# State-space layer on eight cores: the two halves of x in the opening, step sizes ahead of tile 0

## Chip, cores and metric

One Trainium2 chip, all 8 cores, one launch. The metric is the device time in microseconds of the slowest core; three runs are given, and one profiled execution. Engines are named as in the profile: PE is TensorE, DVE VectorE, ACT ScalarE, POOL GpSimd, SP the queue that issues loads.

## What is computed

x (1024 rows of 512, float32) is normalised row by row. From it a Mamba-2 layer with 128 heads of 64 channels, 8 groups, chunks of 128 rows and a causal convolution of 4 taps, times the silu of a feed-forward branch, plus x:

```python
xn = _layernorm(x, axis=-1)
s = _L0_attn_ref(xn, ...)
g = _silu(_L0_ffn_ref(xn, W_gate, W_up, W_down))
x = x + s * g
# in _L0_attn_ref
proj = jnp.einsum('bsd,ed->bse', x, in_proj_w)        # gate, hBC, dt
hBC = jax.nn.silu(conv(hBC, 4 taps))                  # hs, B, C
dt = jnp.clip(jax.nn.softplus(dt + dt_bias), 0, 100)  # the step sizes
A_cum = jnp.cumsum(dt * A)                            # decays between and within chunks
Y = Y_diag + Y_off + hs * D
out = grouped_rms(Y * silu(gate)) * norm_w @ out_proj_w
```

## The kernel before

Core c computes chunk c of the output, 128 rows, and for it needs the rows ahead of it. It gets a window of 1024 rows that ends with its own chunk (`x`, ST = 8 tiles of 128 rows, zeros in front), so every core does the same work. There is no exchange between cores.

**Precision.** Every product is done in three passes: x and each weight tile (128 x 512) are split in a high part (`xn_hi`, `w_hi`, a copy to fp32r by ACT) and a low part (`xn_lo` by DVE, `w_lo` by POOL, the original less the high one), and PE sums low x high, high x low and high x high. A window product over 1024 columns is 24 matmuls of 512 columns.

**The stream of weights.** `STREAM` lists all weight tiles in order of use; SP loads them in pairs of 512 KB (`load_weights`) into three pair buffers (`raw`), each load waiting until the low parts of the pair three before are made. ACT (`split_high`) and POOL (`split_low`) turn each tile into a slot of a ring of 9. `slot_weights(s)` gives the tiles of slot s.

**Slots.** The main loop runs over 72 slots. In slot s PE makes tile s of the channels (`window_product` into `proj[s % 2]`), turns tile s-2 back (`turn_tile` into `flip`) and does the jobs of the slot (`do_job`): pieces of the gate, output, feed-forward (`ffg`, `ffu`) and C products into `bank[0]` and `bank[1]`. ACT begins the convolution of the tile (`first_tap`, L560), DVE adds three more taps (`later_taps`, L925), ACT takes the Tanh, DVE makes the silu (L934), DVE weighs the turned tile with `fac` (L825).

**The opening.** The order of every engine is written out by hand; each executes its list in order and waits on semaphores. SP and ACT each issue four of the eight loads of x (x0, x2, x4, x6 on SP's queue, x1, x3, x5, x7 on ACT's), SP then weight pair 0, the parameters, and the other pairs. DVE takes the statistics of x0 to x3 (L732, L735), then of x4 to x7; POOL makes `rstd` of each half with a power (L409); ACT normalises x0 to x2 (`BY_ACT` = 3, centred L526, scaled L530), DVE the other five (L745). PE turns all eight (L1046, four transposes each) into eight PSUM banks named by `x_bank`; ACT copies each to `xn_hi` (L535), DVE subtracts to `xn_lo` (L750). Then PE makes tile 0 and the `dt` product (`step_terms`), does job ffg 0 while ACT copies the `dt` product to `e_z` (L645), and turns that to rows (L1097), which sets `dt_mm` to 2.

**The step sizes.** DVE adds the bias (L765), ACT takes Abs and Exp (L545, L547), DVE adds one (L769) and forms the error term (L771), ACT takes Ln and Exp (L551, L553; Ln needs another function table, and Tanh afterwards the first again), DVE ends with five passes, the last of which writes `adt` (L784). In slot 2, behind tile 2, PE sums `adt` over rows and chunks (`steps_behind`, L1106 to L1112, the last part from sums that POOL makes, L488), ACT takes the exponentials, and PE goes on to the first product on turned data (L1204). In slot 3 DVE makes `fac` from them (L792).

In slot 1 the tiles are `in` 1, four of `ffu` 0 and `c` 0; in slot 2 `in` 2 alone.

Of the kernel before, what the change touches and what calls it, by code (L numbers as in the profile page):

```python
# [60 lines left out]
BY_ACT = 3  # L61
# [61 lines left out]
def slot_weights(s):  # L123

    w = [("in", s)]
    if s == 0:
        w.append(("dt",))
# [51 lines left out]
def build_program():  # L179
# [15 lines left out]
    with ExitStack() as ctx:  # L195
# [169 lines left out]
        def _(sp):  # L365
            for z in range(0, ST, 2):
                sp.dma_start(x_rows[z], x[z * P:(z + 1) * P, :]).then_inc(x_in[z], 16)
# [11 lines left out]

            load_weights(0)  # L380
            sp.dma_start(rows[:, :, :].rearrange("p a h -> p (a h)"),
# [15 lines left out]
        def _(pool):  # L397
# [8 lines left out]
            for n2 in range(2):  # L406
# [15 lines left out]
            split_lows(slot_weights(0))  # L422
# [48 lines left out]
            for s in range(TILES):  # L471
# [11 lines left out]
                if s == SUMS - 1:  # L483
                    pool.wait_ge(pro_dve, 8)
# [24 lines left out]
        def _(act):  # L509
# [23 lines left out]
            for z in range(ST):  # L533
                act.wait_ge(x_t, z + 1)
                act.activation(xn_hi[:, :, z * P:(z + 1) * P], x_bank(z).rearrange("p (k e) -> p k e", k=KT),  # L535
                               ACT.Copy).then_inc(xh, 1)
# [189 lines left out]
        def _(dve):  # L726

            for n2 in range(2):
                zs = slice(n2 * ST // 2, (n2 + 1) * ST // 2)
                for z in range(zs.start, zs.stop):  # L730
                    dve.wait_ge(x_in[z], 16)
                    dve.bn_stats(st6[:, z, :], x_rows[z]).then_inc(bn, 1)  # L732
                for z in range(zs.start, zs.stop):
# [3 lines left out]
                dve.tensor_scalar(var[:, zs], mv[:, zs, 1:2].rearrange("p t a -> p (t a)"), EPS, None, ALU.add).then_inc(var_eps, 1)  # L737
                if n2 == 0:
                    dve.tensor_scalar(neg_mean[:, :], mv[:, 0:BY_ACT, 0:1].rearrange("p t a -> p (t a)"), -1.0, None,
                                      ALU.mult).then_inc(mean_set, 1)  # L740
            dve.wait_ge(powed, 1)
            for z in range(BY_ACT, ST):
                if z == ST // 2:
                    dve.wait_ge(powed, 2)
                dve.tensor_scalar(x_rows[z], x_rows[z], mv[:, z, 0:1], rstd[:, z:z + 1],  # L745
                                  ALU.subtract, ALU.mult).then_inc(normed, 1)
            for z in range(ST):
                dve.wait_ge(xh, z + 1)
                cols = slice(z * P, (z + 1) * P)
                dve.tensor_tensor(xn_lo[:, :, cols], x_bank(z).rearrange("p (k e) -> p k e", k=KT),  # L750
                                  xn_hi[:, :, cols].bitcast(F32), ALU.subtract).then_inc(xl, 1)
# [10 lines left out]
            def step_sizes():  # L762
# [4 lines left out]
                read_job(0, 1)  # L767
# [269 lines left out]
        def _(pe):  # L1037
# [169 lines left out]
            for s in range(TILES):  # L1207
# [4 lines left out]
                if s == 0:  # L1212
                    step_terms()
# [88 lines left out]
```

## Time and profile before

| | us |
|---|---|
| median of 3 runs | 757.33 (755.31 to 759.8) |
| profiled execution, device time | 755.44 |
| its longest span (core 7) | 753.4 |
| spans of the eight cores | 749.0 to 753.4 |
| PE busy on core 7 | 723.9 (96%) |
| DVE, POOL, ACT busy | 631.4, 562.3, 456.6 |

The span goes from a core's first to its last instruction; the device time of the same execution is 2.0 us longer. Core 7 is the slowest and is meant where no core is named. Line numbers are those of the kernel before. A timeline row reads: start, length, engine, line, operation, tile written <- tiles read, shape, count; in brackets how long the engine idled before, and what ended that. A row of several instructions gives the length from the start of the first to the end of the last.

### The profile page before, as it was taken

The page shows a single profiled execution, that of the slowest core. Times are in us where ns is not written, and L with a number is a line of the kernel's source. Part 1 is how long each engine was busy: PE and PEld are TensorE (multiplying, and loading weights), DVE is VectorE, ACT ScalarE, POOL GpSimd, SP SyncE. Part 2 cuts the span into 40 slices and gives each one's busy share as a digit, 9 for nine tenths or more (in the row PEclk, how much of TensorE's full clock was granted, in tenths as well). Part 3 has the DMA queues.
Part 4 walks back from the last instruction along what each step waited for, and adds up shares of the span by engine and source line. Part 5 has one row for each costly group of instructions (what it writes and reads, how often), then busy time and mean ns, then how long its engine had stood idle before and what let it go on. Part 6 is the DMA issues. An engine that isn't in the chain of part 4 may idle for free.

```text
span 753.4 us, 12981 instructions; the slowest of 8 cores (749.0 to 753.4 us)
## 1 busy us (share of the span) xinstructions
PE 723.9 (96%) x3680; PEld 603.6 (80%) x3680; DVE 631.4 (84%) x713; ACT 456.6 (61%) x704; POOL 562.3 (75%) x385
## 2 busy tenths in 40 slices
PE   2989899999999999999999999999999999999987
PEld 2867788788888888888888888888888888888762
DVE  4688988898898888888898888888898898888863
ACT  4575757476746676476646676467656675567620
POOL 2565687468983899668984899668984899668940
PEclk9999999999999999999999999999999999999998
DMA  7225432312330233222330244122330244122233
GB/s 217 86 84 192 125 107 82 114 57 86 102 151 29 84 113 142 83 60 83 111 140 29 85 120 149 69 75 80 98 140 29 84 137 153 47 85 85 87 109 140
DMA packets 21093, 76.31 MB, mean 101 GB/s; under 512 B 2720, under 2 KB 3104, under 8 KB 20000
## 3 DMA queue, kind: packets, MB, share of 16 engines
q1 hardware_dynamic: 19152, 65.98, 26.8%
q10 hardware_dynamic: 1872, 9.50, 3.3%
q8 instruction: 32, 0.52, 0.3%
q14 instruction: 37, 0.30, 0.1%
HBM read 75.15 MB, written 0.33 MB: 100 GB/s over the span
## 4 chain that ended last, share of the span: by engine, by line
PE 83%; DVE 5%; issue 3%; DMA 3%; POOL 2%; ACT 2%; ACTq 0%; DVEq 0%; POOLq 0%; SPq 0%
PE proj L1082 47%; PE bank L1062 10%; PE bank L1150 10%; PE flip L1202 7%; PE bank L1158 3%; DMA raw<-weights 2%; PE flip L1204 2%; POOL w_lo L414 2%; DMA x_dt<-x 2%; DVE u L925 1%; PE bank L1082 1%; PE proj L1175 1%; PE bank L1163 1%; ACT w_hi L515 1%; DVE fac L792 1%
## 5 line engine op out<-in xcount | busy, mean ns | idle before, releaser
L414 POOL TENSOR_TENSOR w_lo<-raw,w_hi 128x512 fp32r<-128x512 f32 x219 | 321.9, 1499 | 52.1 <-ACT w_hi L515 52.1
L925 DVE SCALAR_TENSOR_TENSOR u<-proj,cv,u 128x1021 f32<-128x1021 f32 (+2 forms) x216 | 276.0, 1278 | 18.8 <-ACT u L560 3.8
L450 POOL TENSOR_TENSOR xw_lo<-xw,xw_hi 128x896 fp32r<-128x896 f32 x63 | 134.0, 2128 | 85.5 <-ACT xw_hi L622 85.5
L1082 PE MATMUL proj<-xn_hi,w_lo 128*128 128x512 f32 x584 | 159.8, 395 | 3.4 <-DVE u L925 1.7
L1082 PE MATMUL proj<-xn_hi,w_hi 128*128 128x512 f32 x584 | 156.6, 390 | 0.0
L1082 PE MATMUL proj<-xn_lo,w_hi 128*128 128x512 f32 x584 | 156.6, 390 | 0.0
L515 ACT ACTIVATE w_hi<-raw 128x512 fp32r<-128x512 f32 x225 | 127.7, 623 | 41.9 <-DMA raw<-weights 39.5
L629 ACT ACTIVATE th<-u 128x1024 f32<-128x1024 f32 x72 | 76.2, 1058 | 112.0 <-DVE u L925 112.0
L934 DVE SCALAR_TENSOR_TENSOR u<-th,u 128x1024 f32<-128x1024 f32 x72 | 129.0, 1792 | 5.6 <-ACT th L629 5.4
L1082 PEld LDWEIGHTS proj<-xn_lo,w_hi 128*128 128x128 f32 x584 | 109.6, 188 | 23.4
L1082 PEld LDWEIGHTS proj<-xn_hi,w_hi 128*128 128x128 f32 x584 | 109.6, 188 | 23.1
L1082 PEld LDWEIGHTS proj<-xn_hi,w_lo 128*128 128x128 f32 x584 | 106.9, 188 | 25.2 <-issue 4.8
L825 DVE TENSOR_TENSOR xw<-flip,fac 128x896 f32<-128x896 f32 x64 | 69.5, 1087 | 35.0 <-PE flip L1202 34.6
L560 ACT ACTIVATE u<-proj,cv 128x1024 f32<-128x1024 f32 x72 | 86.5, 1201 | 6.5 <-PE flip L1202 4.4
L622 ACT ACTIVATE xw_hi<-xw 128x896 fp32r<-128x896 f32 x64 | 60.9, 952 | 31.6 <-PE bank L1150 19.5
L1202 PEld LDWEIGHTS flip<-ident,u 128*128 128x128 f32 x512 | 59.6, 140 | 10.5 <-issue 2.4
L1202 PE MATMUL flip<-ident,u 128*128 128x128 f32 x512 | 66.4, 272 | 1.5 <-DVE skip L832 1.5
L460 POOL TENSOR_TENSOR mix<-seg,cb 128x512 f32<-128x512 f32 x32 | 43.7, 1367 | 0.0
L608 ACT ACTIVATE seg<-cum_rows,cum_col 128x128 f32<-128x128 f32 x128 | 40.7, 389 | 0.0
L1062 PE MATMUL bank<-w_hi,xn_lo 128*128 128x512 f32 (+1 forms) x88 | 35.7, 406 | 0.3 <-POOL w_lo L414 0.3
L1062 PE MATMUL bank<-w_hi,xn_hi 128*128 128x512 f32 (+1 forms) x88 | 33.9, 386 | 0.0
L1062 PE MATMUL bank<-w_lo,xn_hi 128*128 128x512 f32 (+1 forms) x88 | 33.9, 385 | 0.0
(174 smaller groups left out, 834.6 us busy)
## 6 DMA issues: line engine op xcount, KB each, us to landing
raw<-weights SPq DMA_DIRECT2D x122, 512.0 KB, 3.6
cum_rows<-cum_heads ACTq DMA_DIRECT2D x8, 1024.0 KB, 7.2
u<-x SPq DMA_DIRECT2D x2, 256.0 KB, 5.3
u<-x ACTq DMA_DIRECT2D x2, 256.0 KB, 5.7
th<-x SPq DMA_DIRECT2D x1, 256.0 KB, 8.0
th<-x ACTq DMA_DIRECT2D x1, 256.0 KB, 8.6
x_dt<-x SPq DMA_DIRECT2D x1, 256.0 KB, 9.2
x_dt<-x ACTq DMA_DIRECT2D x1, 256.0 KB, 11.3
```

The source lines that it names most:

```text
L414: pool.tensor_tensor(w_lo[:, j % RING, :], raw[:, j % (2 * RAW_PAIRS), :], w_hi[:, j % RING, :].bitcast(F32), ALU.subtract).then_inc(lo_po ...
L450: pool.tensor_tensor(xw_lo[:, :, c:c + P], xw[:, t % 2, :].rearrange("p (z c) -> p z c", c=P), xw_hi[:, :, c:c + P].bitcast(F32), ALU.subt ...
L515: act.activation(w_hi[:, j % RING, :], raw_tile(j), ACT.Copy).then_inc(hi_set, 1)
L560: act.activation(u[n % 2][:, :], proj[n % 2][:, :], ACT.Identity, bias=cv[:, 5 * n + 4:5 * n + 5], scale=cv[:, 5 * n + 3:5 * n + 4]).then_ ...
L629: act.activation(th[:, :], u[n % 2][:, :], ACT.Tanh).then_inc(tanhed, 1)
L825: dve.tensor_tensor(two_heads(xw[:, t % 2, :]), two_heads(flip[:, 0:OWN]), fac[:, 0:PRE, 2 * t:2 * t + 2].unsqueeze(3).to_broadcast([P, PR ...
L925: dve.scalar_tensor_tensor(out=u[n % 2][:, back:S], in0=proj[n % 2][:, 0:S - back], scalar=cv[:, 5 * n + j:5 * n + j + 1], in1=u[n % 2][:, ...
L934: dve.scalar_tensor_tensor(out=u[n % 2][:, :], in0=th[:, :], scalar=1.0, in1=u[n % 2][:, :], op0=ALU.add, op1=ALU.mult).then_inc(silued, 1)
L1062: last = mm(dst, a, b[:, 0:dst.shape[-1]], start=(i == 0 and j == 0), stop=(i == len(ws) - 1 and j == 2))
L1082: last = mm(d, a[:, k, :], v[:, k, cols], start=(j == 0 and k == 0), stop=(j == 2 and k == KT - 1))
L1150: last = mm(dst[:, :], a[:, g % 2, z, :], v[:, z, :], start=(j == 0 and z == 0), stop=(j == 2 and z == PRE - 1))
L1202: last = pe.transpose(chunk(flip, z), chunk(u[n % 2], z), ident[:, :])
```

## The change

- The weight stream of slot 0 begins with `dt`, then `in` 0, then ffg 0. SP issues pair 0 between x2 and x4.
- ACT normalises x0 alone, DVE x1 to x7.
- DVE: statistics of x0 to x3, their variances, statistics of x4; then x1 to x3 are normalised; statistics of x5, x6; `xn_lo` of x0, x1; statistics of x7 and the variances of the second half; `xn_lo` of x2, x3; then x4 to x7 are normalised, and their `xn_lo` made.
- POOL: `rstd` of the first half, the low parts of `dt` and `in` 0, `rstd` of the second half, the other low parts.
- ACT: `xn_hi` of x0 to x3, high parts of `in` 0 and two ffg tiles, `xn_hi` of x4 to x7, the other two.
- PE (`opening`): turns x0 to x3, makes the first half (512 columns) of `dt` and of `in` 0, turns x4 to x7, makes the second halves, turns the step terms, and then does job ffg 0. The banks of x0, x1 and of x2, x3 are exchanged.
- The step sizes: one is added by ACT as an Identity pass, not by DVE; DVE does `later_taps` of tile 0 between the bias and the error term. ACT splits two tiles of slot 1 ahead of `first_tap` of tile 0, two behind the exponentials, and the last two and that of slot 2 behind the logarithms (before: one, then five ahead of the step sizes, and that of slot 2 between Exp and Ln).

```diff
-BY_ACT = 3
+BY_ACT = 1
...
-    w = [("in", s)]
-    if s == 0:
-        w.append(("dt",))
+    w = [("in", s)] if s else [("dt",), ("in", 0)]
...
-            return (halves(proj[0], 0), halves(proj[0], 1), halves(proj[1], 0), halves(proj[1], 1), halves(flip, 0),
+            return (halves(proj[1], 0), halves(proj[1], 1), halves(proj[0], 0), halves(proj[0], 1), halves(flip, 0),
...
+            load_x(range(0, ST // 2, 2))
             load_weights(0)
+            load_x(range(ST // 2, ST, 2))
...
-            for n2 in range(2):
+            def powers(n2):
...
-            split_lows(slot_weights(0))
+            powers(0)
+            split_lows(slot_weights(0)[:2])
+            powers(1)
+            split_lows(slot_weights(0)[2:])
...
+            x_high(range(ST // 2))
+            for j in first_slot[1:4]:
+                split_high(j)
+            x_high(range(ST // 2, ST))
+            for j in first_slot[4:]:
+                split_high(j)
...
-            for j in first_slot[1:]:
-                split_high(j)
-
-            def step_sizes():
+
+            def exponentials():
 
                 act.wait_ge(pro_dve, 1)
                 act.activation(e_z, z_dt, ACT.Abs).then_inc(pro_act, 1)
                 act.wait_ge(pro_act, 2)
                 act.activation(e_z, e_z, ACT.Exp, scale=-1.0).then_inc(pro_act, 1)
-                for w in slot_weights(2):
-                    split_high(POS[w])
-                act.wait_ge(pro_dve, 2)
+                act.wait_ge(pro_act, 3)
+                act.activation(u_z, e_z, ACT.Identity, bias=1.0).then_inc(pro_act, 1)
+
+            def logarithms():
+
+                act.wait_ge(pro_act, 4)
                 act.activation(dt, u_z, ACT.Ln).then_inc(pro_act, 1)
-                act.wait_ge(pro_act, 4)
+                act.wait_ge(pro_act, 5)
                 act.activation(inv, dt, ACT.Exp, scale=-1.0).then_inc(pro_act, 1)
 
...
             for s in range(TILES):
                 if s == 0:
 
+                    act.wait_ge(dt_mm, 1)
+                    act.activation(e_z, proj[1][:, :], ACT.Copy).then_inc(dt_out, 1)
+                    second_slot = [POS[w] for w in slot_weights(1)]
+                    for j in second_slot[:2]:
+                        split_high(j)
                     act.wait_ge(params, 4)
                     first_tap(0)
-                    split_high(POS[("in", 1)])
-                    act.wait_ge(dt_mm, 1)
-                    act.activation(e_z, proj[1][:, :], ACT.Copy).then_inc(dt_out, 1)
+                    exponentials()
+                    for j in second_slot[2:4]:
+                        split_high(j)
                     read_job(0, 1)
-                    for w in slot_weights(1)[1:]:
+                    logarithms()
+                    for j in second_slot[4:]:
+                        split_high(j)
+                    for w in slot_weights(2):
                         split_high(POS[w])
-                    step_sizes()
...
+            statistics(range(half))
+            variances(range(half))
+            dve.tensor_scalar(neg_mean[:, :], mv[:, 0:BY_ACT, 0:1].rearrange("p t a -> p (t a)"), -1.0, None,
+                              ALU.mult).then_inc(mean_set, 1)
+            statistics(range(half, half + 1))
             dve.wait_ge(powed, 1)
+            normalise(range(BY_ACT, half))
+            statistics(range(half + 1, ST - 1))
+            x_low(range(2))
+            statistics(range(ST - 1, ST))
+            variances(range(half, ST))
+            x_low(range(2, half))
+            dve.wait_ge(powed, 2)
+            normalise(range(half, ST))
+            x_low(range(half, ST))
 
...
-                read_job(0, 1)
-                dve.wait_ge(pro_act, 3)
-                dve.tensor_scalar(u_z, e_z, 1.0, None, ALU.add).then_inc(pro_dve, 1)
-                dve.wait_ge(pro_dve, 2)
+                later_taps(1)
+                dve.wait_ge(pro_act, 4)
                 dve.scalar_tensor_tensor(out=e_z, in0=u_z, scalar=-1.0, in1=e_z, op0=ALU.add,
                                          op1=ALU.subtract).then_inc(pro_dve, 1)
-                dve.wait_ge(pro_act, 4)
+                read_job(0, 1)
+                dve.wait_ge(pro_act, 5)
                 dve.scalar_tensor_tensor(out=z_dt, in0=z_dt, scalar=0.0, in1=dt, op0=ALU.max, op1=ALU.add).then_inc(pro_dve, 1)
-                dve.wait_ge(pro_act, 5)
-                dve.wait_ge(pro_dve, 3)
+                dve.wait_ge(pro_act, 6)
+                dve.wait_ge(pro_dve, 2)
                 dve.tensor_tensor(e_z, e_z, inv, ALU.mult).then_inc(pro_dve, 1)
+                dve.wait_ge(pro_dve, 4)
+                dve.tensor_tensor(z_dt, z_dt, e_z, ALU.subtract).then_inc(pro_dve, 1)
                 dve.wait_ge(pro_dve, 5)
-                dve.tensor_tensor(z_dt, z_dt, e_z, ALU.subtract).then_inc(pro_dve, 1)
+                dve.tensor_scalar(dt, z_dt, 0.0, DT_MAX, ALU.max, ALU.min).then_inc(pro_dve, 1)
                 dve.wait_ge(pro_dve, 6)
-                dve.tensor_scalar(dt, z_dt, 0.0, DT_MAX, ALU.max, ALU.min).then_inc(pro_dve, 1)
-                dve.wait_ge(pro_dve, 7)
 
...
+            def half_product(w, n2, d):
+
+                hi, lo = (t.rearrange("p (k e) -> p k e", k=KT) for t in weight_ready(w))
+                pe.wait_ge(xh, ST // 2 * (n2 + 1))
+                for j, (a, v) in enumerate(((lo, xn_hi), (hi, xn_hi), (hi, xn_lo))):
+                    if j == 2:
+                        pe.wait_ge(xl, ST // 2 * (n2 + 1))
+                    for k in range(KT):
+                        last = mm(d, a[:, k, :], v[:, k, n2 * 512:(n2 + 1) * 512], start=(j == 0 and k == 0),
+                                  stop=(j == 2 and k == KT - 1))
+                return last
+
+            def opening():
+
+                half = ST // 2
+                turn_x(range(half))
+                pe.wait_ge(xl, 1)
+                half_product(("dt",), 0, halves(proj[1], 0))
+                half_product(("in", 0), 0, halves(proj[0], 0))
+                turn_x(range(half, ST))
+                half_product(("dt",), 1, halves(proj[1], 1)).then_inc(dt_mm, 1)
+                half_product(("in", 0), 1, halves(proj[0], 1)).then_inc(proj_mm, 1)
                 pe.wait_ge(dt_out, 1)
                 for z in range(ST):
                     last = pe.transpose(chunk(flip, z), chunk(e_z, z), ident[:, :])
                 last.then_inc(dt_mm, 1)
+                do_job(0, 0)
 
...
             for s in range(TILES):
-
-                passed(pe, taps, 3 * (s - 1))
-                last = window_product(("in", s), [slice(0, 512), slice(512, S)], [halves(proj[s % 2], n2) for n2 in range(2)])
-                last.then_inc(proj_mm, 1)
                 if s == 0:
-                    step_terms()
+                    opening()
+                else:
+
+                    passed(pe, taps, 3 * (s - 1))
+                    last = window_product(("in", s), [slice(0, 512), slice(512, S)],
+                                          [halves(proj[s % 2], n2) for n2 in range(2)])
+                    last.then_inc(proj_mm, 1)
```

## Rows read from the trace of the kernel before

**Rows 1.** Spans and clock of the cores, the view of all cores.

```profile
core 6: 749.0 us, clock 1.000
core 7: 753.4 us, clock 0.997
```

**Rows 2.** Busy by stage, core 7: stage, length, PE, PEld, DVE, ACT, POOL, clock, DMA, GB/s.

```profile
12.40:21.40 9.00, 7.13 (x33) 6.41 (x33) 6.45 (x16) 5.35 (x10) 2.44 (x2) 1.00 0.46 161
200.00:700.00 500.00, 500.00 (x2603) 424.43 (x2602) 435.64 (x474) 315.65 (x485) 405.26 (x267) 1.00 0.28 94
```

**Rows 3.** Timeline of core 6: start us, length us, engine, line, operation.

```profile
54.58 2.02 PE L1204 MATMUL flip<-c_t,u 128*128 128x128 f32 x16 [0.82 <-ACT e_cum L573]
```

**Rows 4.** Timeline of core 7: issues of loads, first weight split.

```profile
2.43 0.60 SPq L367 DMA_DIRECT2D x_dt<-x  x1
...
14.75 0.63 ACT L515 ACTIVATE w_hi<-raw 128x512 fp32r<-128x512 f32 x1 [1.24 <-DMA raw<-weights]
```

**Rows 5.** DMA issues of core 7, 0 to 16 us: size, median us to landing.

```profile
x_dt<-x SPq DMA_DIRECT2D x1, 256.0 KB, 9.2
```

**Rows 6.** Timeline of core 7, the opening, all engines.

```profile
8.91 0.37 DVE L735 BATCH_NORM_AGGREGATE mv<-st 128x2 f32<-128x6 f32 x4
...
9.70 1.02 POOL L409 TENSOR_TENSOR rstd<-var,power 128x4 f32<-128x4 f32 x1 [7.89 <-DVE var L737]
...
9.72 1.95 ACT L526 ACTIVATE u<-u,neg_mean 128x512 f32<-128x512 f32 x3 [5.04 <-DVE neg_mean L739]
...
10.11 1.28 DVE L732 BATCH_NORM_STATS2 st<-th 128x6 f32<-128x512 f32 x2 [0.48 <-DMA th<-x]
...
15.29 2.27 ACT L535 ACTIVATE xn_hi<-proj 128x512 fp32r<-128x512 f32 x4
...
16.46 1.26 POOL L414 TENSOR_TENSOR w_lo<-raw,w_hi 128x512 fp32r<-128x512 f32 x1
...
16.60 1.86 DVE L745 TENSOR_SCALAR th<-th,mv,rstd 128x512 f32<-128x512 f32 x2 [0.98 <-POOL rstd L409]
...
18.39 0.99 DVE L745 TENSOR_SCALAR x_dt<-x_dt,mv,rstd 128x512 f32<-128x512 f32 x2
...
19.30 2.47 DVE L750 TENSOR_TENSOR xn_lo<-proj,xn_hi 128x512 fp32r<-128x512 f32 x4
...
21.39 1.17 PE L1082 MATMUL proj<-xn_hi,w_lo 128*128 128x512 f32 x4
```

**Rows 7.** Line L1046: ns min/median/max, first and last start us.

```profile
L1046 PE MATMUL flip<-ident,th x8: 421/421/445, 18.2 to 19.7; 128*128 128x128 f32 x8
```

**Rows 8.** Line L1097, the same shape later.

```profile
L1097 PE MATMUL flip<-ident,ff_h x8: 271/272/273, 35.1 to 35.9; 128*128 128x128 f32 x8
```

**Rows 9.** Timeline of core 7, step sizes.

```profile
28.52 4.05 DVE L925 SCALAR_TENSOR_TENSOR u<-proj,cv,u 128x1021 f32<-128x1021 f32 x3 [2.00 <-ACT u L560]
...
35.11 1.03 PE L1097 MATMUL flip<-ident,ff_h 128*128 128x128 f32 x8
...
36.26 1.23 DVE L765 TENSOR_TENSOR mix<-flip,rows 128x1024 f32<-128x1024 f32 x1 [3.68 <-PE flip L1097]
...
36.63 8.99 POOL L414 TENSOR_TENSOR w_lo<-raw,w_hi 128x512 fp32r<-128x512 f32 x6 [4.62 <-ACT w_hi L515]
...
39.61 1.06 ACT L547 ACTIVATE ff_h<-ff_h 128x1024 f32<-128x1024 f32 x1
...
42.36 1.28 ACT L551 ACT_TABLE_LOAD   x1
...
51.44 1.74 PE L1106 MATMUL flip<-xw,later 128*128 128x512 f32 x4
...
55.28 0.46 PE L1111 MATMUL flip<-mix,ones 128*128 128x128 f32 x2 [1.87 <-POOL mix L488]
...
57.86 2.02 PE L1204 MATMUL flip<-c_t,u 128*128 128x128 f32 x16 [0.82 <-ACT e_cum L573]
...
61.23 1.09 DVE L813 TENSOR_TENSOR cb_lo<-flip,cb_hi 128x896 fp32r<-128x896 f32 x1 [2.12 <-ACT cb_hi L666]
```

More of the change, by code:

```diff
@@ L365, in _, with load_x @@
         def _(sp):
-            for z in range(0, ST, 2):
-                sp.dma_start(x_rows[z], x[z * P:(z + 1) * P, :]).then_inc(x_in[z], 16)
+            def load_x(zs):
+                for z in zs:
+                    sp.dma_start(x_rows[z], x[z * P:(z + 1) * P, :]).then_inc(x_in[z], 16)
             def load_weights(q):
@@ L483, in _ @@
                 if s == SUMS - 1:
-                    pool.wait_ge(pro_dve, 8)
+                    pool.wait_ge(pro_dve, 7)
                     for z in range(PRE - 3, -1, -1):
@@ L726, in _, with statistics, variances @@
         def _(dve):
-            for n2 in range(2):
-                zs = slice(n2 * ST // 2, (n2 + 1) * ST // 2)
-                for z in range(zs.start, zs.stop):
+            half = ST // 2
+            def statistics(zs):
+                for z in zs:
                     dve.wait_ge(x_in[z], 16)
                     dve.bn_stats(st6[:, z, :], x_rows[z]).then_inc(bn, 1)
-                for z in range(zs.start, zs.stop):
+            def variances(zs):
+                for z in zs:
                     dve.wait_ge(bn, z + 1)
@@ L736, in _ @@
                 dve.wait_ge(stat, zs.stop)
[L737 to L740, printed above, removed]
-            dve.wait_ge(powed, 1)
[L742 to L751, printed above, removed]
+                dve.tensor_scalar(var[:, zs.start:zs.stop], mv[:, zs.start:zs.stop, 1:2].rearrange("p t a -> p (t a)"), EPS,
+                                  None, ALU.add).then_inc(var_eps, 1)
@@ new lines, in normalise, with x_low @@
+            def normalise(zs):
+                for z in zs:
+                    dve.tensor_scalar(x_rows[z], x_rows[z], mv[:, z, 0:1], rstd[:, z:z + 1],
+                                      ALU.subtract, ALU.mult).then_inc(normed, 1)
+            def x_low(zs):
+                for z in zs:
+                    dve.wait_ge(xh, z + 1)
+                    cols = slice(z * P, (z + 1) * P)
+                    dve.tensor_tensor(xn_lo[:, :, cols], x_bank(z).rearrange("p (k e) -> p k e", k=KT),
+                                      xn_hi[:, :, cols].bitcast(F32), ALU.subtract).then_inc(xl, 1)
@@ L1039, in _, with turn_x @@
             pe.wait_ge(consts, 1)
-            for z in range(ST):
-                if z < BY_ACT:
-                    pe.wait_ge(scaled, z + 1)
-                else:
-                    pe.wait_ge(normed, z + 1 - BY_ACT)
-                for k in range(KT):
-                    last = pe.transpose(x_bank(z)[:, k * P:(k + 1) * P], x_rows[z][:, k * P:(k + 1) * P], ident[:, :])
-                last.then_inc(x_t, 1)
+            def turn_x(zs):
+                for z in zs:
+                    if z < BY_ACT:
+                        pe.wait_ge(scaled, z + 1)
+                    else:
+                        pe.wait_ge(normed, z + 1 - BY_ACT)
+                    for k in range(KT):
+                        last = pe.transpose(x_bank(z)[:, k * P:(k + 1) * P], x_rows[z][:, k * P:(k + 1) * P], ident[:, :])
+                    last.then_inc(x_t, 1)
             def weight_ready(w):
@@ L1070, in window_product @@
                 for n2, (d, cols) in enumerate(zip(dst, parts_of_window)):
-                    passes = [(lo, xn_hi), (hi, xn_lo), (hi, xn_hi)]
-                    if w == ("in", 0):
-                        passes = [(lo, xn_hi), (hi, xn_hi), (hi, xn_lo)]
-                    for j, (a, v) in enumerate(passes):
-                        if w == ("in", 0) and j != 1:
-                            pe.wait_ge(xl if j else xh, ST // 2 * (n2 + 1))
-                        if w == ("in", 0) and j == 0:
-                            pe.wait_ge(xl, n2 + 1)
+                    for j, (a, v) in enumerate([(lo, xn_hi), (hi, xn_lo), (hi, xn_hi)]):
                         for k in range(KT):
```

18 lines of the change are left out of this document (9 added, 9 removed).

## The prediction

> **What bounds the kernel now.** I read the cores first: their spans differ by 4.4 us, and core 7 is the slowest [rows 1]. Then the busy time by stage: from 200 to 700 us TensorE is busy in all 500 of 500 us [rows 2], so nothing there can take in a late start, and nothing there is touched by this change. Then the opening of two cores: tile 0's product on turned data (L1204) starts at 54.58 us on core 6 and at 57.86 us on core 7 [rows 3, 9]; from there to the end it is 694.4 and 695.5 us. A delay of the opening is therefore paid one to one at the end, and I only have to move that one start, which I call T. On core 7 T is 57.86. Behind T, VectorE stands idle 2.12 us for `cb_hi`, which is copied from what that product writes [rows 9], so work that VectorE finishes earlier ahead of T does not move what follows T.
>
> TensorE takes its first full product at 21.39 [rows 6] and from there works without a break to 35.11, the transposes of the step sizes [rows 6, 9]: 60 matmuls in 13.72 us, 0.229 us each (12 are 2.7 us, a window product of 24 is 5.5 us). It then runs to 51.44 with hardly a gap, and idles 1.87 us ahead of L1111 and 0.82 us ahead of T [rows 9]. So what the change can win is: an earlier first product, and those 1.87 us.
>
> **The order of the loads.** Weight pair 0 (512 KB) is put ahead of x4 and x6 on SP's queue. Before, x6 lands at 2.43 + 9.2 = 11.6 [rows 4, 5] and the pair at 14.7, where ScalarE's first split starts [rows 4]: 3.1 us for 512 KB, 1.55 for each 256 KB. In the new order the pair takes x6's place, 11.6; x4 comes 1.55 later, 13.2; x6 at 14.7. Before, x4 landed at 10.1, where its statistics begin [rows 6]. This is the step that speaks most against the change: VectorE does `statistics(4)` ahead of the normalising of x1 to x3, so three x tiles of the first half now wait behind a tile of the second. The bounds of x4's landing are 10.1 (no loss) and 14.7 (last on its queue); I take 13.2. The small parameter loads behind move nowhere, since the bytes ahead of them are the same.
>
> **The first half.** x4's statistics end at 13.85 (two take 1.28); x1, x2, x3 are normalised at 0.5 us each (two take 0.99, [rows 6]), so the first goes to TensorE at 14.4. The share of ScalarE (x0 alone, 1.3 us instead of 3.9, three passes being 1.95) and its split of `dt`, which waits for the pair at 11.6 and has the copies to `xn_hi` queued behind it, are done by 12.4, ahead of x1's turn, and cost nothing; were the pair as late as before, 14.7, all copies would wait for it. The 12 transposes take 0.21 us each (eight start between 18.2 and 19.7, [rows 7]), up to 17.1; the copy to `xn_hi` is 0.57 (four in 2.27) and starts 0.25 later: 18.0. The first product starts at 18.1, against 21.39: 3.3 us earlier, with `w_lo` of `dt` made meanwhile.
> Its third pass wants x_low(3). VectorE reaches it as follows: x3 normalised 15.4, two statistics 16.7, two `xn_lo` of 0.62 (four in 2.47) 17.9, statistics(7) 18.6, variances 0.7 (from 8.91 to GpSimd's start at 9.70, [rows 6]) 19.3, two more `xn_lo` 20.5. The first two passes end at 19.9, so TensorE waits 0.6. `dt` ends at 21.5 and tile 0 at 24.2.
>
> **The turn of the second half.** GpSimd makes `rstd` of the second half only behind the low parts of `dt` and tile 0, and ScalarE splits tile 0 only behind `xn_hi` of x3: high part 18.7, low part 1.26 later, 20.1, `rstd` (1.02 to 1.2) 21.3. VectorE's normalising then meets GpSimd's next two low parts. Before, the first of two such passes ended 1.4 us after its start, behind a `w_lo` of 16.46 to 17.72, and both took 1.86, where two without company took 0.99 [rows 6]. I take two of the four so: x4 22.8, x5 24.2, x6 24.7, x7 25.2. TensorE, free at 24.2, turns them at 0.45 us each and ScalarE copies them at 0.57: `xn_hi` of x7 is there at 27.1. TensorE stands about 1.1 us. Second halves of `dt` and tile 0: 5.5. The transposes of the step sizes start at X = 32.6, against 35.11, but 12 matmuls of job ffg (2.7 us) are moved behind them: tile 1's product starts at 36.1, against 35.9. The 3.3 us are gone: 0.6 and 1.1 of waits, and 1.8 of turning the second half, which lay ahead of the first product before. ScalarE's copy of the step terms (1.06, [rows 9]) lies beside tile 0's second half (2.7); without that cover it would cost 1.1.
>
> The SBUF page of the Trainium skill, "Who interferes with whom", makes the port pair of VectorE and GpSimd an exclusive lock on which the second comer stands for the whole instruction; the 1.4 us row is one case of it, and by the rule all four passes could stand, a rival below.
>
> **The step sizes (from X).** TensorE needs 0.8 for eight transposes, 2.7 for the job, 5.5 for tile 1, 2.1 for three tiles of job ffu (nine matmuls): it wants the fourth at X + 11.1. ScalarE now splits this fourth tile, `c` and tile 2 behind the logarithms; before, four tiles of the job and `c` were split ahead of the step sizes. Its chain: VectorE's add starts 1.15 behind X and takes 1.23 [rows 9], X + 2.5; Abs, Exp and the new Identity of 1.06 + 0.08 each [rows 9], X + 5.9 (Identity replaces VectorE's pass, price zero since VectorE waits for it either way); two splits of 0.6, X + 7.1; Tanh 0.6; table load 1.28, X + 9.0; Ln and Exp, X + 11.3; the split, X + 11.9; GpSimd's low part 1.3 to 1.5 (six in 8.99 beside VectorE, [rows 9]): X + 13.2 to 13.4. TensorE waits 2.2 us there and 0.6 for `c` (bounds together: 0 if the splits came in time, 3.2 with 1.5 us a piece). `c` itself, 12 matmuls 132 wide, is between 1.2 (at a transpose's pace) and 2.7; I take 1.6. Tile 2 starts at X + 16.3 and ends at X + 21.8. VectorE's three taps of tile 0 (4.05, [rows 9]) now stand between the add and the next step: they end at X + 6.5, 0.6 behind the Identity, and Ln, X + 10.1, is later anyway. Behind Ln come five passes of VectorE at about 1.25, X + 16.4. Before, TensorE took this result at 51.44 and the sums over it from GpSimd at 55.28 [rows 9], 3.8 later: now X + 20.2, ahead of TensorE. So the 1.87 are won. What is left up to T is 57.86 - 51.44 - 1.9 = 4.5: T = X + 26.3 = 58.9, 1.0 us later than before.
>
> **The clock.** The granted clock reads 1.00 in the opening as in the steady stage [rows 2], yet the 128x128 transposes take 421 ns there and 272 later [rows 7, 8], and start 0.21 us apart against 0.11: they run as at the lower level, 1.2 GHz, after TensorE had been idle, and the full products from 21.39 on run at 2.4. In the new kernel full products come at 18.1, where the transposes of before were still slow. Each 512-wide matmul at the lower level costs 0.2 more. Bounds: none, and 24 of them, 4.8 less the wait of 0.6. I take 0.4 us, the price of two behind the wait, since the low end is nearer to the row of 21.39.
> "TensorE: Matmul & The Clock Gate" of the Trainium skill, "What's actually happening", says that throttled is the default and activity releases it; by this rule the earlier products may well start slow, which is rival C.
>
> **Sum.** +1.0 + 0.4 = +1.4 us on the profiled execution, 755.4: 756.8. The median of the runs shown is 1.9 above that execution. I carry 1.2 of it, since a late x7, which makes core 7 the last now, matters less in the new order: 758.0.
>
> **Rivals.**
> (B) x4 is not late, or the splits of slot 1 come in time: with x4 at 10.1 the normalising is set by `rstd` at 10.7, X is 2.1 earlier, T 56.8, 1.1 earlier than before; with half of the 2.8 us wait gone too, 2.5 earlier. That is 754.5 to 756. For it: x5 and x7 share the engines with x4; against: the 3.1 us between x6 and the pair [rows 4, 5]. It decides from x4 landing before 12.1.
> (C) The lower clock lasts through both half products: 4.2 us more at X, T = 63.1, 762. For it: transposes were still slow at 19.7 [rows 7]. Against: the products of before were fast from the first on [rows 6, 9]. It decides if over 16 of them come slow.
> (D) All four normalising passes stand behind GpSimd: 4 x 1.75 from 21.3, x7 at 28.3 instead of 25.2 and 2.7 behind TensorE's need, 760.7. The rows show one that stood for certain; there are two low parts ready to meet, not four.
> (E) What makes the slow core slow in other runs is the last x alone: the new kernel misses all 1.9 us of it, 756.8.
>
> **Numbers.** Forecast 0.50, B 0.22, C 0.13, D 0.07, E 0.08. The likeliest one's own range is 756 to 760. Half a per cent is 3.8 us, about what a measurement of this kernel can tell from no change. Faster by more needs B in full and a calm run (the three differ by 4.5 us): 0.12. Slower by more is C and the ends of D and of the forecast: 0.18. The rest, 0.70, is within. Range 754 to 762.
>
> **What would show it.** x4's statistics starting past 12.5, with VectorE idle ahead of them; first full product at 18 to 18.5; GpSimd's second `rstd` past 20; the step transposes at 32 to 33.5; TensorE waiting near X + 11 for a `w_lo` released by ScalarE's split; no wait for the sums of the steps; T near 59. Wrong it would be if T came below 57, or if the stage behind T changed its length by over 1 us.

## The result, and the profile after

The changed kernel takes 762.03 us (median) against 756.61; the ratio is 1.0069, 95% interval 1.0048 to 1.0090: some 5 us slower (3.6 to 6.8). The forecast was 758.0, with 1.4 us more on the profiled execution and a range of 754 to 762; the median lies at the upper end of that range. The median of the kernel before differs from one set of experiments to the next, because disturbed runs are in it and not in the ratios; so the ratios are what is compared. The profiled execution took 762.1 us; its slowest core is core 2.

I use three marks: the first product, X (the step transposes, L1097 before, L1148 after) and T (the first product on turned data, L1204 before, L1256 after). The view of all cores, after (span, mean granted clock):

```profile
core 2: 760.2 us, clock 0.996
...
core 4: 756.4 us, clock 0.994
```

The opening of core 2 after, from its timeline (start us, length us, engine, line, operation; idle before):

```profile
12.05 0.61 ACT L520 ACTIVATE w_hi<-raw 128x512 fp32r<-128x512 f32 x1
...
12.30 0.70 DVE L754 BATCH_NORM_STATS2 st<-th 128x6 f32<-128x512 f32 x1 [2.15 <-DMA th<-x]
12.80 1.27 POOL L416 TENSOR_TENSOR w_lo<-raw,w_hi 128x512 fp32r<-128x512 f32 x1 [1.53 <-ACT w_hi L520]
12.91 2.35 DVE L766 TENSOR_SCALAR u<-u,mv,rstd 128x512 f32<-128x512 f32 x3
...
14.50 2.79 PE L1088 MATMUL proj<-ident,u 128*128 128x128 f32 x12 [1.12 <-DVE u L766]
...
18.13 2.04 PE L1132 MATMUL proj<-xn_hi,w_lo 128*128 128x512 f32 x4 [0.84 <-ACT xn_hi L541]
...
18.65 1.31 POOL L416 TENSOR_TENSOR w_lo<-raw,w_hi 128x512 fp32r<-128x512 f32 x1 [4.58 <-ACT w_hi L520]
...
19.92 1.01 POOL L411 TENSOR_TENSOR rstd<-var,power 128x4 f32<-128x4 f32 x1
...
20.89 2.69 POOL L416 TENSOR_TENSOR w_lo<-raw,w_hi 128x512 fp32r<-128x512 f32 x2
21.04 2.83 DVE L766 TENSOR_SCALAR th<-th,mv,rstd 128x512 f32<-128x512 f32 x2 [1.00 <-POOL rstd L411]
...
23.38 1.34 PE L1132 MATMUL proj<-xn_hi,w_lo 128*128 128x512 f32 x4
...
29.29 1.16 PE L1132 MATMUL proj<-xn_hi,w_lo 128*128 128x512 f32 x4 [0.99 <-ACT xn_hi L541]
```

Against [rows 6] the reader is to see: VectorE stands 2.15 us for x4 ahead of x1 to x3, which are normalised only from 12.91 on. The first of these three passes took 1.44 us, beside GpSimd's low part of `dt` (12.80 to 14.07), the other two 0.53 each. The first product comes at 18.13, 3.3 us earlier than at 21.39. But its 12 matmuls take from 18.13 to 23.38, 5.25 us, where 12 took 2.7 before; they are 0.43 us apart instead of 0.23. And the first product of the second half starts at 29.29 behind a wait for `xn_hi`. Two of the normalising passes took 2.83 us beside GpSimd's two low parts, the next two 0.99.

The step sizes and slots 1 and 2, same core, which answer to [rows 9]:

```profile
34.82 1.03 PE L1148 MATMUL flip<-ident,ff_h 128*128 128x128 f32 x8
...
35.97 1.23 DVE L804 TENSOR_TENSOR mix<-flip,rows 128x1024 f32<-128x1024 f32 x1 [2.84 <-PE flip L1148]
...
45.92 1.65 ACT L520 ACTIVATE w_hi<-raw 128x512 fp32r<-128x512 f32 x3
...
46.67 5.74 POOL L416 TENSOR_TENSOR w_lo<-raw,w_hi 128x512 fp32r<-128x512 f32 x3 [1.97 <-ACT w_hi L520]
47.51 2.10 DVE L817 TENSOR_TENSOR mix<-mix,ff_h 128x1024 f32<-128x1024 f32 x1
...
48.68 0.47 PE L1104 MATMUL bank<-w_hi,xn_lo 128*128 128x512 f32 x1 [2.60 <-POOL w_lo L416]
...
50.88 0.78 PE L1115 MATMUL bank<-xn_hi,w_lo 128*128 128x132 f32 x4 [1.27 <-POOL w_lo L416]
...
53.17 2.01 PE L1115 MATMUL proj<-xn_hi,w_lo 128*128 128x512 f32 x4
...
60.99 1.66 PE L1158 MATMUL flip<-xw,later 128*128 128x512 f32 x4
...
65.22 2.02 PE L1256 MATMUL flip<-c_t,u 128*128 128x128 f32 x16 [0.82 <-ACT e_cum L587]
```

ScalarE's last three splits of this slot start at 45.92, X + 11.1. Their low parts on GpSimd take 5.74 us for three, 1.9 each, beside VectorE's pass of 2.10 (the same pass takes 1.23 in experiment 1, where GpSimd rests meanwhile). TensorE waits 2.60 us for the fourth ffu tile and 1.27 us for `c`. Tile 2 starts at 53.17 and the sums at 60.99: 7.8 us for 24 matmuls that took 5.7 before. The wait of 1.87 us for GpSimd's sums is gone, as forecast. T is 65.22, against 57.86; from T to the end it is 695.0 us, against 695.5. T is 7.4 us later, and the stage behind it 0.5 shorter: the 6.8 us between the two longest spans all lie ahead of T.

The busy time by stage of core 2 (PE, PEld, DVE, ACT, POOL, granted clock, DMA share, GB/s):

```profile
18.00:23.00 5.00, 4.87 (x12) 3.84 (x13) 3.89 (x10) 1.54 (x3) 4.35 (x4) 1.00 0.34 107
...
50.80:53.20 2.40, 2.32 (x13) 2.35 (x13) 2.30 (x2) 0.00 (x0) 1.62 (x1) 0.59 0.59 181
53.20:57.90 4.70, 4.70 (x12) 3.71 (x12) 4.18 (x7) 4.35 (x8) 3.68 (x6) 0.50 0.05 19
```

Behind the two waits TensorE's granted clock reads 0.59 and then 0.50, which is 1.2 GHz. In the opening it reads 1.00 over 18 to 23, though the rows of the timeline show matmuls at the lower pace there.

Core 1 of the same execution shows the opening without that:

```profile
17.96 1.17 PE L1132 MATMUL proj<-xn_hi,w_lo 128*128 128x512 f32 x4 [0.84 <-ACT xn_hi L541]
...
32.18 1.04 PE L1148 MATMUL flip<-ident,ff_h 128*128 128x128 f32 x8
...
62.59 2.02 PE L1256 MATMUL flip<-c_t,u 128*128 128x128 f32 x16 [0.82 <-ACT e_cum L587]
```

From first product to X it is 14.2 us there and 16.7 on core 2 (core 4 is like core 1, the others lie between 15.6 and 16.7). X to T is 30.3 to 30.4, on core 5 29.95. The slow matmuls of the opening cost up to 2.5 us, and they come on six cores of eight, so the slowest core has them. Why cores 1 and 4 were spared is not shown: TensorE idled 2.26 and 1.27 us there between the transposes of x0 and x1, and 1.1 to 1.5 on the others.

### The profile page after: what moved, and what is told of

Its sections match the earlier page's. It is cut to its first block, busy times and chain, and to the rows that moved or that the text cites. A ratio compares the mean times of both kernels' runs of the same rounds, so it can differ in the third digit from the quotient of the medians.

```text
span 760.2 us, 12982 instructions; the slowest of 8 cores (756.4 to 760.2 us)
## 1 busy us (share of the span) xinstructions
PE 727.0 (96%) x3680; PEld 605.7 (80%) x3680; DVE 635.1 (84%) x714; ACT 453.9 (60%) x701; POOL 563.0 (74%) x385
## 4 chain that ended last, share of the span: by engine, by line
PE 82%; issue 4%; DVE 4%; ACT 4%; POOL 3%; DMA 3%; SPq 0%; ACTq 0%; DVEq 0%; POOLq 0%
PE proj L1115 45%; PE bank L1104 9%; PE bank L1202 9%; PE flip L1254 6%; PE bank L1210 3%; POOL w_lo L416 2%; PE flip L1256 2%; PE proj L1132 2%; DMA raw<-weights 2%; PE bank L1115 2%; DMA th<-x 1%; ACT w_hi L520 1%; DVE u L963 1%; PE proj L1227 1%; PE bank L1215 1%
## 5 line engine op out<-in xcount | busy, mean ns | idle before, releaser
L963 DVE SCALAR_TENSOR_TENSOR u<-proj,cv,u 128x1021 f32<-128x1021 f32 (+2 forms) x216 | 276.1, 1278 | 16.7 <-ACT u L574 1.5
L1115 PE MATMUL proj<-xn_hi,w_lo 128*128 128x512 f32 x568 | 156.2, 397 | 3.4 <-DVE u L963 1.9
L1115 PE MATMUL proj<-xn_lo,w_hi 128*128 128x512 f32 x568 | 153.1, 391 | 0.0
L1115 PE MATMUL proj<-xn_hi,w_hi 128*128 128x512 f32 x568 | 153.0, 391 | 0.0
L1115 PEld LDWEIGHTS proj<-xn_lo,w_hi 128*128 128x128 f32 x568 | 107.2, 189 | 23.0
L1115 PEld LDWEIGHTS proj<-xn_hi,w_hi 128*128 128x128 f32 x568 | 107.2, 189 | 22.7
L1115 PEld LDWEIGHTS proj<-xn_hi,w_lo 128*128 128x128 f32 x568 | 104.6, 189 | 24.8 <-issue 4.7
## 6 DMA issues: line engine op xcount, KB each, us to landing
x_dt<-x SPq DMA_DIRECT2D x1, 256.0 KB, 11.1
```

What stands on the lines that cost most here:

```text
L963: dve.scalar_tensor_tensor(out=u[n % 2][:, back:S], in0=proj[n % 2][:, 0:S - back], scalar=cv[:, 5 * n + j:5 * n + j + 1], in1=u[n % 2][:, ...
L1115: last = mm(d, a[:, k, :], v[:, k, cols], start=(j == 0 and k == 0), stop=(j == 2 and k == KT - 1))
```

## The experiments

Two theories at the start. S: the loss is ScalarE's order in slot 1, the three splits behind the logarithms, and the slow matmuls behind the waits. O: the loss is the opening, x4's statistics and the slow matmuls ahead of X. Unless said otherwise an edit is made to the changed kernel.

**1. All splits of slot 1 ahead of the exponentials.**

```diff
                     first_tap(0)
+                    for j in second_slot[2:]:
+                        split_high(j)
                     exponentials()
-                    for j in second_slot[2:4]:
-                        split_high(j)
+                    for w in slot_weights(2):
+                        split_high(POS[w])
                     read_job(0, 1)
                     logarithms()
-                    for j in second_slot[4:]:
-                        split_high(j)
-                    for w in slot_weights(2):
-                        split_high(POS[w])
```

> The changed kernel, with ScalarE's splits of slot 1 all ahead of the exponentials and that of slot 2 ahead of Tanh. X is the start of the step transposes, T that of the first product on turned data; changed kernel: X 34.8, T 65.2, 762.0 us. Theory S (the loss is the late splits: waits of 2.6 and 1.3 us for w_lo in slot 1, and matmuls at the lower clock behind them): X stays, both waits go, tile 2 runs at 0.227 us a matmul, T comes 6 to 7 us earlier, 755 to 756 us. Theory O (the loss is the opening: x4's statistics and slow matmuls ahead of X): T moves by under 1 us, 761 to 762. Third (the step chain, now 1.2 us later at ScalarE, becomes the wait of TensorE ahead of T): both waits go, but TensorE waits 2 us or more for the sums, 757 to 758.

Measured: 754.59 us, ratio to the kernel before 0.9965 (0.9943 to 0.9987). Timeline of its slowest core, 6:

```profile
34.63 1.04 PE L1146 MATMUL flip<-ident,ff_h 128*128 128x128 f32 x8
...
36.76 5.08 POOL L416 TENSOR_TENSOR w_lo<-raw,w_hi 128x512 fp32r<-128x512 f32 x4 [0.36 <-ACT w_hi L520]
...
47.90 1.13 PE L1113 MATMUL proj<-xn_hi,w_lo 128*128 128x512 f32 x4
...
57.64 2.02 PE L1254 MATMUL flip<-c_t,u 128*128 128x128 f32 x16 [0.82 <-ACT e_cum L587]
```

X is where it was, 34.63; T is X + 23.0 on every core, instead of X + 30.0 to X + 30.4. The four low parts take 1.27 us each while VectorE reads its taps from PSUM, no wait is left between X and T but the 0.8 us ahead of T, and tile 2 takes 5.5 us. The third expectation, that the step chain becomes the wait, did not come in. S holds: 7.4 us of 762 are this order. O is not needed for the loss against the kernel before; what the opening costs by itself follows in experiments 2 and 8. That the kernel is now faster than the one before (by 2.6 us, 1.0 to 4.3) rests on the ratio alone: the profiled executions took 755.41 and 755.44 us, and T is 57.64 against 57.86 on their slowest cores. The profiled execution of the kernel before was a short one: its eight spans average 750.7 us, against 752.0 over the runs of it that this ratio rests on.

**2. x4's statistics behind the normalising of x1 to x3.**

```diff
-            statistics(range(half, half + 1))
             dve.wait_ge(powed, 1)
             normalise(range(BY_ACT, half))
-            statistics(range(half + 1, ST - 1))
+            statistics(range(half, ST - 1))
```

> The changed kernel, with x4's statistics behind the normalising of x1 to x3 on VectorE. If x4's landing holds the first half (prediction's first step): x1 is normalised at 11.5 instead of 12.9, the first product comes 1.3 to 1.5 us earlier, 760.5 us. If the clock follows TensorE's start and not the products', a part is lost again in slow matmuls: 761 to 762. X to T stays at 30.4 under every theory.

Measured: 760.69 us, ratio 1.0048 (1.0029 to 1.0067). Core 7, the slowest:

```profile
10.94 1.46 DVE L766 TENSOR_SCALAR u<-u,mv,rstd 128x512 f32<-128x512 f32 x3 [1.23 <-POOL rstd L411]
...
11.85 3.65 PE L1087 MATMUL proj<-ident,u 128*128 128x128 f32 x16 [11.85 <-ACT u L535]
...
12.83 1.29 DVE L754 BATCH_NORM_STATS2 st<-th 128x6 f32<-128x512 f32 x2 [0.44 <-DMA th<-x]
...
16.33 2.04 PE L1131 MATMUL proj<-xn_hi,w_lo 128*128 128x512 f32 x4 [0.84 <-ACT xn_hi L541]
```

VectorE normalises as soon as `rstd` is there, the 16 transposes run in one go, and the first product is at 15.5 to 17.1 on the eight cores instead of 16.8 to 18.2. X is 29.8 to 33.2 instead of 31.8 to 34.8. The slow matmuls stay. x1's pass is no longer met by the low part of `dt`: all three passes take 1.46 us. The gain at the end, about 1.3 us by the medians, is as expected, but the two intervals overlap; the trace carries it. In this execution core 7 is the last by what comes behind T, where it takes 698.0 us, against 693.7 to 695.2 on the others: TensorE waits there 2.4 us for one load of weights in the last 60 us. On every other core of every profiled execution here the stage behind T takes 693.3 to 696.9 us, so its length is fixed to within 3.6 us and not exactly.

**3. TensorE kept at work ahead of x.**

```diff
             pe.wait_ge(consts, 1)
+            for _ in range(64):
+                pe.transpose(bank[1][:, 0:P], ident[:, :], ident[:, :])
```

> The changed kernel, with 64 transposes of the identity on TensorE ahead of x (their result is overwritten and read by nobody). Theory O with the clock: 128x512 matmuls of the first half products start 0.23 us apart on all cores, as on cores 1 and 4 of the changed kernel (first product to X 14.2 us there, 16.7 on core 2); X 2.5 us earlier on the slow cores, 759.5 us. If the clock is set by something else: unchanged, 762. X to T stays 30.4, with slow matmuls in tile 2 as before, since the wait in slot 1 stays.

Measured: 761.41 us, ratio 1.0058 (1.0028 to 1.0088). Six cores go from first product to X in 15.0 us (15.9 on core 4, 16.5 on core 3): their matmuls are at full pace, and TensorE waits for `xn_lo` instead, 0.70 us on core 1. Core 3 is the slowest:

```profile
14.61 1.60 PE L1090 MATMUL proj<-ident,u 128*128 128x128 f32 x12 [2.96 <-DVE u L766]
17.52 2.04 PE L1134 MATMUL proj<-xn_hi,w_lo 128*128 128x512 f32 x4 [1.31 <-DVE xn_lo L773]
```

It idled 2.96 us, waiting for x1, behind the transposes of x0, and its first product (2.04 for four) is slow again; the six cores at full pace had idled 1.6 to 2.3 us in the same place (core 4, 1.86 us ahead of x0 and 1.59 behind it). So the pace of the first products does follow what TensorE did ahead of them, but the slowest core still has the loss, and the gain of 0.6 us is within what can be told from none; the 2.5 us that I expected did not come.

**4. The kernel before, with the late splits alone.**

```diff
-                    for w in slot_weights(1)[1:]:
+                    for w in slot_weights(1)[1:4]:
                         split_high(POS[w])
                     step_sizes()
+                    for w in slot_weights(1)[4:] + slot_weights(2):
+                        split_high(POS[w])
...
-                for w in slot_weights(2):
-                    split_high(POS[w])
                 act.wait_ge(pro_dve, 2)
```

> The kernel before, with one part of the change alone: ScalarE splits the fourth ffu tile, c and tile 2 behind the logarithms. Theory S: TensorE waits for their low parts in slot 1, tile 2 starts 4 to 5 us later, slow matmuls come on top, the 1.9 us wait for the sums goes: 3 to 6 us slower than before, 760 to 762. Theory O: within 1 us of before, 756 to 758.

Measured: 760.32 us, ratio 1.0043 (1.0022 to 1.0064), some 3.3 us slower. Core 7 (not the slowest), TensorE:

```profile
44.34 0.77 PE L1062 MATMUL bank<-w_hi,xn_lo 128*128 128x512 f32 x1 [3.59 <-POOL w_lo L414]
...
46.55 1.09 PE L1082 MATMUL bank<-xn_hi,w_lo 128*128 128x132 f32 x4 [0.59 <-POOL w_lo L414]
...
49.14 2.01 PE L1082 MATMUL proj<-xn_hi,w_lo 128*128 128x512 f32 x4
```

The waits are 3.59 and 0.59 us (the second 0.6 to 1.3 over the cores), `c` and the first half of tile 2 run at the lower pace. T is 63.88 on the slowest core, 1, against 57.86. One part of the change alone, on the old opening, makes most of its loss.

**5. Edits 1 and 2 together** (both diffs above).

> The changed kernel with both edits of the first two experiments: all splits of slot 1 ahead of the exponentials, x4's statistics behind the normalising of x1 to x3. X to T 23.0 as in the first, X 1.5 to 2 us earlier as in the second: T 54 to 56 on all cores, 753 us, if the two add. Rival: with products starting at 16 more of them come slow and X gains nothing on the slowest core: 754.6.

Measured: 752.81 us, ratio 0.9958 (0.9936 to 0.9979). T is 53.6 to 55.7, against 55.8 to 57.6 in experiment 1, X to T 23.0. In the traces the two add; the ratios differ by 0.5 us only, which can't be told from none.

**6. Transposes of the identity in the two waits of slot 1.** They take the place of the idle time, not of the waits.

```diff
+                    if w == ("ffu", 0, 3):
+                        for _ in range(22):
+                            pe.transpose(bank[1][:, 0:P], ident[:, :], ident[:, :])
                     hi, lo = weight_ready(w)
...
                 if kind == "c":
+                    if g == 0:
+                        for _ in range(10):
+                            pe.transpose(bank[1][:, 0:P], ident[:, :], ident[:, :])
```

> The changed kernel with 22 transposes of the identity on TensorE ahead of the fourth ffu tile of slot 1 and 10 ahead of c, where it waits for w_lo (results overwritten, read by nobody). It splits the loss of slot 1: if the slow matmuls of c and tile 2 are the wait's work, they come at 0.227 us, T is 2.5 to 3 us earlier and the kernel at 759 to 760 us, the waits themselves (3.9 us) staying. If they are slow for another reason, nothing changes, 762.

Measured: 759.97 us, ratio 1.0047 (1.0032 to 1.0062). Core 7:

```profile
45.33 2.57 PE L1104 MATMUL bank<-ident 128*128 128x128 f32 x22
48.11 0.47 PE L1107 MATMUL bank<-w_hi,xn_lo 128*128 128x512 f32 x1 [0.21 <-POOL w_lo L416]
...
50.33 0.63 PE L1118 MATMUL bank<-xn_hi,w_lo 128*128 128x132 f32 x4 [0.20 <-POOL w_lo L416]
...
52.02 1.17 PE L1118 MATMUL proj<-xn_hi,w_lo 128*128 128x512 f32 x4 [0.16 <-POOL w_lo L416]
...
61.82 2.02 PE L1262 MATMUL flip<-c_t,u 128*128 128x128 f32 x16 [0.82 <-ACT e_cum L587]
```

All matmuls behind the waits are at full pace, and X to T is 27.5 instead of 30.4. That divides the 7.4 us of experiment 1: 2.9 are slow matmuls behind the waits, 4.5 the late low parts themselves. By the medians of the runs the first share is 2.1 us.

**7. Edits 1, 2 and 3 together.**

> The kernel of both edits with 64 transposes of the identity ahead of x. If slow matmuls of the first half products still cost something there: X 1 to 2 us earlier than with both edits alone, 752 us. If the first products wait for xn_lo and rstd anyway: no change, 753.

Measured: 753.22 us, ratio 0.9952 (0.9933 to 0.9972), no difference from experiment 5 that can be told. Six cores reach X by 30.8, core 4 at 31.1; core 5, the slowest, only at 32.88. The slowest core sets the time.

**8. The old halves, the new step sizes.** Edit 1, and loads, statistics, normalising and turning of x as in the kernel before; TensorE then makes all of `dt`, tile 0, the step transposes, and job ffg. The parts of the edit on the number of tiles that ScalarE normalises and on TensorE:

```diff
-BY_ACT = 1
+BY_ACT = 3
...
-                turn_x(range(half))
+                turn_x(range(ST))
                 pe.wait_ge(xl, 1)
                 half_product(("dt",), 0, halves(proj[1], 0))
-                half_product(("in", 0), 0, halves(proj[0], 0))
-                turn_x(range(half, ST))
                 half_product(("dt",), 1, halves(proj[1], 1)).then_inc(dt_mm, 1)
+                half_product(("in", 0), 0, halves(proj[0], 0))
                 half_product(("in", 0), 1, halves(proj[0], 1)).then_inc(proj_mm, 1)
```

> The opening of x as in the kernel before (loads, statistics, normalising and turning of all eight tiles ahead of any product, x0 to x2 by ScalarE), but dt as the first product, the step transposes ahead of job ffg, and the step sizes as in the changed kernel with all splits of slot 1 ahead of the exponentials. If the gain of the first experiment is the order of the step sizes alone: T at 54 to 55.5, 752 to 753.5 us, as good as or better than with both edits. If meeting the first half of x early is worth its 1 to 3 us at X: 1 to 2 us slower than both edits, 754 to 755.

Measured: 751.79 us, ratio 0.9935 (0.9912 to 0.9959): faster than both kernels, and no worse than experiment 5. Experiment 1, the same kernel with the halves, took 754.59: the halves as the change has them cost 2.8 us by the medians (the two intervals just overlap). Its slowest core and that of experiment 5, TensorE (first product, X, T):

```profile
21.26 1.63 PE L1121 MATMUL proj<-xn_hi,w_lo 128*128 128x512 f32 x4
...
32.71 1.04 PE L1136 MATMUL flip<-ident,ff_h 128*128 128x128 f32 x8
...
55.75 2.02 PE L1244 MATMUL flip<-c_t,u 128*128 128x128 f32 x16 [0.85 <-ACT e_cum L582]
```

```profile
16.87 2.04 PE L1129 MATMUL proj<-xn_hi,w_lo 128*128 128x512 f32 x4 [0.84 <-ACT xn_hi L541]
...
32.69 1.04 PE L1145 MATMUL flip<-ident,ff_h 128*128 128x128 f32 x8
...
55.70 2.02 PE L1253 MATMUL flip<-c_t,u 128*128 128x128 f32 x16 [0.82 <-ACT e_cum L587]
```

The first product comes 4.4 us later than with halves, and X at the same time: 11.45 us lie between, 50 matmuls' worth for 48, where the halves need 15.8. Meeting the first half of x early gave nothing here, even with x4's statistics out of the way. What this kernel has beyond the one before is the step sizes' part alone: `dt` first, its transposes ahead of the job (2.7 us of TensorE's work that the chain on ScalarE and VectorE now runs beside), Identity on ScalarE, VectorE's taps of tile 0 inside the chain, all splits of slot 1 ahead of it. Which of these counts most was not tried apart. The ratio makes it 4.9 us (3.1 to 6.7), but of that the traces show 2.1 at T, 55.75 against 57.86 on the slowest cores, and 0.9 behind it; where the rest lies is open.

**9. Experiment 8 with 72 transposes ahead of x.**

> The kernel with the old halves and the new step sizes, with 72 transposes of the identity on TensorE ahead of x. If the 32 transposes of x at 0.21 us each set the first product there: first product 0.5 to 1.5 us earlier, 750.5 to 751.5 us. If VectorE's normalising and xn_lo set it: 751.8 as without.

Measured: 752.81 us, ratio 0.9951 (0.9932 to 0.9971): no gain. On its slowest core, 1, TensorE still idled 1.75 us ahead of x4, since VectorE waited 0.98 us for the second `rstd`, and the 16 transposes behind took 0.21 us each again. The first product was at 18.9 to 20.1, against 18.3 to 21.3. VectorE's chain sets when x4 can be turned; how much of the way from there to the first product is the slow transposes was not divided.

**10. x4 loaded ahead of pair 0.**

```diff
-            load_x(range(0, ST // 2, 2))
+            load_x(range(0, ST // 2 + 2, 2))
             load_weights(0)
-            load_x(range(ST // 2, ST, 2))
+            load_x(range(ST // 2 + 2, ST, 2))
```

> The changed kernel with x4 loaded ahead of weight pair 0 (x0, x2, x4, pair 0, x6). Prediction's first step: x4 lands 2 us earlier, near 10.3, its statistics cost the first half no wait, but the pair lands 1.5 us later (13.2) and ScalarE's copies stand behind its split: first product within 0.5 us of the changed kernel, 761.5 to 762. Rival (only x4 matters): first product 1.4 us earlier as with its statistics moved, 760.7.

Measured: 760.80 us, ratio 1.0059 (1.0016 to 1.0102). Core 7:

```profile
9.98 0.69 DVE L754 BATCH_NORM_STATS2 st<-th 128x6 f32<-128x512 f32 x1
...
12.65 0.63 ACT L520 ACTIVATE w_hi<-raw 128x512 fp32r<-128x512 f32 x1 [0.69 <-DMA raw<-weights]
...
16.59 2.04 PE L1132 MATMUL proj<-xn_hi,w_lo 128*128 128x512 f32 x4 [0.84 <-ACT xn_hi L541]
```

x4 is there by 9.98, the pair at 12.65 with a wait of ScalarE, and the first product at 15.3 to 17.2 over the cores. I had expected no gain, since the copies stand behind the pair; the rival was right: ScalarE waited only 0.69 us for the pair. By the medians it is 1.2 us, close to the 1.3 of experiment 2, told from the changed kernel by the trace rather than by its wide interval.

## Why the prediction was off: its steps

- **T to the end is fixed; only T counts.** Held: 695.0 us after, 695.5 before (experiment 2 has the one exception).
- **Order of the loads, x4 late.** Held in kind: x4's statistics at 12.30 with VectorE idle ahead (11.4 to 13.1 over the cores), forecast 13.2. I named it as what speaks most against the change. Experiments 2 and 10 price it at about 1.3 us, the smallest of the three losses (this, the clock in the opening, slot 1).
- **First product 18.1.** Measured 18.13, by luck: x4's statistics began 0.9 us earlier than forecast, and x1's pass took 1.44 us beside GpSimd's low part of `dt`, 0.9 more than the 0.5 I gave it. The wait of 0.6 for `xn_lo` ahead of the third pass did not come on core 2, whose slow matmuls filled it.
- **Turn of the second half.** `rstd` at 19.92 to 20.93 (forecast 21.3), two of four passes held up (2.83 us, forecast 2.9), about 1 us of wait for `xn_hi` (forecast 1.1). Rival D, all four, did not come: there were two low parts to meet.
- **The clock, mis-sized.** I took 0.4 us for two slow matmuls and argued from the fast first products of the kernel before, which came 3 us later. Twelve or thirteen came slow on core 2, up to 2.5 us; X was 34.8 instead of 32.6. [rows 7] were the better guide: the transposes of before were still slow when the new products start. Rival C, all 24 slow, was met half way; its 762 us came, but not by it: up to 2.5 of its 4.2 us were there, and slot 1 made the rest. The page "TensorE: Matmul & The Clock Gate" of the Trainium skill, "What's actually happening", has the throttled clock as the default; the trace agrees, with 0.43 us a matmul on core 2 at 18.13.
- **The waits in slot 1, mis-sized, the largest miss.** The place, the cause and the moment held: the split at X + 11.1 (forecast X + 11.3), the wait released by GpSimd. Its size did not. Low parts took 1.9 us each beside VectorE's passes, not 1.3 to 1.5: waits of 2.6 and 1.3 instead of 2.2 and 0.6. The Trainium skill ("SBUF — State Buffer", "Who interferes with whom") has VectorE passes with two SBUF inputs stand against GpSimd too; the trace agrees here with 1.9 and 2.10 us, and I had looked for such meetings in the opening alone. And I did not ask what the waits do to the clock: 2.9 us more in the trace of experiment 6. Tile 2 started at X + 18.4 instead of X + 16.3, T was X + 30.4 instead of X + 26.3.
- **The sums no longer waited for.** Held; the 1.87 us are won in every variant.
- **The 1.2 us carried from the profiled execution to the median.** None came: 762.1 profiled, 762.03 the median. It covered part of the miss: against the 756.8 of the sum the profiled execution is 5.3 us off, against 758.0 the median is only 4.0 off.
- **Sum.** T was forecast to move by 1.0 and the clock by 0.4; it moved by 7.4 between the two profiled executions. Of the 6 us missed, 1.8 lie ahead of X (34.8 against 32.6 and the 0.4) and 4.1 between X and T.
- **Chances.** I gave 0.18 to slower by over 0.5%, and that is what came. The two clock losses are one mechanism that struck twice; I had it as one rival in one place. The number ended at the edge of the range although two terms, the slow matmuls and the waits of slot 1, were mis-sized: the first at 0.4 us for up to 2.5, the second at 2.8 us for 3.9, with 2.9 more behind them.

## What to carry to other kernels

When work is moved behind a serial chain on one engine (here three weight splits behind Ln and Exp), price what the bound engine does next with those results, not the chain alone; and where that makes TensorE wait, price the matmuls behind the wait at the lower clock as well. An earlier start of TensorE is worth nothing if what follows is fed by the same chain of other engines: the halves started 4.4 us earlier than experiment 8 and reached the same point at the same time. Of a change with several parts, time each alone: the late splits cost 7.4 us here, the new order of the step sizes gained about 5 by the ratio (2.1 of it seen at T), and the halves cost 2.8, or gave nothing with x4's statistics moved.

## What was not expected of the hardware

- The granted clock column reads 0.50 behind the waits of slot 1, in agreement with matmuls 0.43 us apart, but 1.00 in the opening, where the same pace shows. In the opening only the distances of the rows tell the level.
- The lower level followed on waits of 2.60 and 1.27 us; with transposes in their place it did not, on any of the eight cores (X to T 27.5 to 27.6 on all).
- GpSimd's low part took 1.27 us beside VectorE's taps, which read PSUM, and 1.9 us beside passes that read SBUF alone (L817, L819, L822). VectorE's own passes went at the same time from 1.23 to 2.10 with two tiles read (L817) and from 0.69 to 1.57 with one (L819), against experiment 1.
